# Mixture stages: where norms, gating, reciprocals and scalings are done

**Profiler page.** How to read it: one execution, slowest core, us unless ns; L and a number is a source line. 1 busy time by engine, 2 the same in 40 slices (tenths; PEclk the granted TensorE clock), 3 DMA queues, 4 the chain that set the end, 5 groups by cost and what they waited for, 6 DMA issues and landing times. The chain is left out here.

```text
span 695.4 us, 13155 instructions
## 1 busy us (share of the span) xinstructions
PE 592.2 (85%) x4778; PEld 389.6 (56%) x4778; DVE 486.3 (70%) x1344; ACT 314.1 (45%) x667; POOL 251.9 (36%) x220
## 2 busy tenths in 40 slices
PE   6996858888876989899898999997796979988886
PEld 5675747666642523222586788886332233987553
DVE  1355776757466795888646888587758888955695
ACT  2333625655556534345235655323222438943164
POOL 6757961221002110110156676543311138800150
PEclk9997988989985599999999999998898999999998
DMA  6877622020000200000100000004000010000002
GB/s 186 236 246 190 186 75 80 3 66 0 1 1 0 82 0 1 0 1 0 42 8 8 12 12 8 15 1 119 33 1 0 1 42 1 2 3 2 0 1 62
DMA packets 18944, 30.06 MB, mean 43 GB/s; under 512 B 6466, under 2 KB 15810, under 8 KB 18242
## 3 DMA queue, kind: packets, MB, share of 16 engines
q1 hardware_dynamic: 16322, 19.81, 9.9%
q0 software_dynamic: 2560, 9.44, 4.6%
HBM read 27.26 MB, written 1.05 MB: 41 GB/s over the span
## 5 line engine op out<-in xcount | busy, mean ns | idle before, releaser
L177 POOL TENSOR_TENSOR norm_rstd<-norm_var,minus_half 128x16 f32<-128x16 f32 x16 | 47.0, 2938 | 171.1 <-DVE norm_var L171 171.1
L1417 ACT ACTIVATE m_g<-PS,w_slot 128x512 f32<-128x512 f32 x96 | 60.9, 686 | 88.1 <-PE PS L1468 84.4
L1362 DVE TENSOR_TENSOR m_gw<-m_g,PS 128x512 f32<-128x512 f32 x96 | 60.9, 675 | 16.7 <-PE PS L1476 8.1
L1468 PE MATMUL PS<-m_xT,w_slot 64*128 64x512 f32 x192 | 63.6, 671 | 0.6 <-ACT m_g L1417 0.5
L106 PE MATMUL PS<-w_base 128*128 128x128 f32 x350 | 52.8, 301 | 5.6 <-DMA w_base<-in_w_base 4.2
L1492 PE MATMUL PS<-m_gw,w_slot 128*64 128x512 f32 x192 | 56.2, 655 | 1.2 <-DVE m_gw L1362 1.2
L106 PEld LDWEIGHTS PS<-w_base 128*128 128x128 f32 x350 | 44.1, 155 | 12.9 <-issue 6.0
L1476 PE MATMUL PS<-m_gT,m_sel 48*128 48x512 bf16 x96 | 25.0, 412 | 18.8 <-DVE m_gw L1362 14.9
L147 DVE BATCH_NORM_STATS2 norm_halves<-H 128x6 f32<-128x64 f32 x256 | 34.6, 210 | 3.4 <-PEq L2910 3.1
L1476 PEld LDWEIGHTS PS<-m_gT,m_sel 48*128 48x128 bf16 x96 | 5.8, 94 | 53.3 <-DVE m_gw L1362 41.4
L656 POOL TENSOR_TENSOR rff_routed<-rff_routed,rff_shared 128x2048 f32<-128x2048 f32 x8 | 33.4, 4172 | 5.8 <-DMA rff_routed<-in_routed 5.4
(11 more groups left out here) (341 smaller groups left out, 1496.8 us busy)
## 6 DMA issues: line engine op xcount, KB each, us to landing
rff_routed<-in_routed SPq DMA_DIRECT2D x64, 129.0 KB, 2.5
w_slot<-in_w_rat SPq DMA_DIRECT2D x1, 1525.0 KB, 10.9
w_slot<-in_w_win SPq DMA_DIRECT2D x1, 1378.5 KB, 5.8
w_slot<-in_w_m SPq DMA_DIRECT2D x1, 1329.0 KB, 5.6
w_slot<-in_w_early SPq DMA_DIRECT2D x1, 1100.0 KB, 5.3
rat_inv<-in_rat_taps SPq DMA_DIRECT2D x1, 1024.0 KB, 7.5
rat_hf<-in_rat_taps SPq DMA_DIRECT2D x1, 1024.0 KB, 8.0
out<-H SPq DMA_DIRECT2D x8, 128.0 KB, 2.2
```

What stands on the lines that cost most here:

```text
L177: nc.gpsimd.tensor_tensor(N.rstd[:], N.var[:], C.minus_half[:], ALU.pow).then_inc(S["norm_rstd"], 1)
L1362: nc.vector.tensor_tensor(gw[:, i % 2, half, :], g[:, i % 2, half, :], gate_bank[half], ALU.mult)\
L1417: nc.scalar.activation(g[:, i % 2, half, :], hid_bank[(n - 1) % 3], ACT.Gelu, bias=b1[:, s:s + 1])\
L1468: nc.tensor.matmul(hid_bank[n % 3], w1[lane(half), s, :], pair_of(xT, pair)[lane(half)], start=True, stop=True).then_inc(S["hid_ps"], 1)
```

**Old kernel.**

| what | value |
|---|---|
| time, median of 3 runs | 693.63 us (688.99 to 695.63) |
| the profiled execution, its own time | 697.41 us |
| its span in the profile | 695.4 us |
| TensorE matmul busy | 592.2 us (85%) |
| VectorE busy | 486.3 us (70%) |
| ScalarE busy | 314.1 us (45%) |
| GpSimd busy | 251.9 us (36%) |
| mean granted TensorE clock | 0.914 of full speed |

**Task.**

```
xn = (x - mean) * rsqrt(var + eps) * gamma + beta          # per token, over 64 features
logits = xn @ Wr + br                                      # 8 experts
top_vals, top_idx = top_k(logits, 2);  w = softmax(top_vals)
for e in range(8):
    h = gelu(xn @ W1[e] + b1[e]);  y += (h @ W2[e] + b2[e]) * w_full[..., e]
```

**Patch.**

1. In both mixture stages the subtraction of the mean and the multiplication by the inverse deviation, for the second half and for the next stage's first half, go from VectorE to GpSimd (`norm_apply_pool`).
2. The second half's statistics are taken before the loop: the sums over halves between `gating.second(0)` and `gating.weights(0)`, the small operations behind `split_gates(0)`. The next stage's statistics are taken in the steps 20 to 22 of 32 (10 to 12 of 16).
3. The second half's transposes, logits and gating start earlier in the first mixture (gating in steps 6 to 10, was 10 to 12) and are cut finer in both.
4. Ten of the twenty reciprocals in the first mixture go to the attention stage; two sums of squares go from ahead of the loop into its first two steps.
5. Of the eight scalings in the second mixture, four go to GpSimd, and those left on VectorE stand in steps 0, 1, 14 and 15.

```diff
@@ -197,6 +197,19 @@
 
     norm_centre(nc, v, S, x_of, N, xc)
     norm_scale(nc, v, S, N, xc, xn, it)
+
+
+def norm_apply_pool(nc, pool, S, x_of, N, xc, xn, it):
+
+    pool.wait_ge(S["norm_scaled"], it * 3 + 3)
+    for w in range(W):
+        nc.gpsimd.tensor_tensor(xc[:, w], x_of(w), bcast(N.mean[:, w * G4:(w + 1) * G4], 2, D), ALU.subtract)\
+            .then_inc(S["norm_centred"], 1)
+    pool.wait_ge(S["norm_rstd"], it + 1)
+    for w in range(W):
+        pool.wait_ge(S["norm_centred"], it * W + w + 1)
+        nc.gpsimd.tensor_tensor(xn[:, w], xc[:, w], bcast(N.rstd[:, w * G4:(w + 1) * G4], 2, D), ALU.mult)\
+            .then_inc(S["normed"], 1)
 
 
 def prepare_next(nc, v, H, C, stats, apply):
@@ -1155,12 +1168,15 @@
         ins.then_inc(self.S["gate"], 1)
         self.v.wait_ge(self.S["gate"], it * GATE_STEPS + n)
 
-    def first(self, it, ps, br):
+    def first_best(self, it, ps, br):
         nc, t, e8 = self.nc, self.t, lambda ap: bcast(ap, 2, E8)
         self.done(it, 1, nc.vector.tensor_tensor(t.logit[:], ps, br, ALU.add))
         self.done(it, 2, nc.vector.tensor_reduce(t.m[:], t.logit[:], AX, ALU.max))
         self.done(it, 3, nc.vector.tensor_tensor(t.d[:], t.logit[:], e8(t.m[:]), ALU.subtract))
         self.done(it, 4, nc.vector.scalar_tensor_tensor(t.eq[:], t.d[:], 0.0, self.prio, ALU.is_ge, ALU.mult))
+
+    def first(self, it):
+        nc, t, e8 = self.nc, self.t, lambda ap: bcast(ap, 2, E8)
         self.done(it, 5, nc.vector.tensor_reduce(t.m[:], t.eq[:], AX, ALU.max))
         self.done(it, 6, nc.vector.tensor_tensor(t.first[:], t.eq[:], e8(t.m[:]), ALU.is_equal))
         self.done(it, 7, nc.vector.scalar_tensor_tensor(t.rest[:], t.first[:], -1e30, t.d[:], ALU.mult, ALU.add))
@@ -1186,14 +1202,14 @@
 
 
 class Plan:
-    def __init__(self, stats, apply, turn, copy, logits, gate, parts, expand):
-        self.stats, self.apply, self.turn, self.copy, self.logits, self.gate, self.parts, self.expand = (
-            stats, apply, turn, copy, logits, gate, parts, expand)
+    def __init__(self, turn, copy, logits, gate, parts, expand, pieces):
+        self.turn, self.copy, self.logits, self.gate, self.parts, self.expand, self.pieces = (
+            turn, copy, logits, gate, parts, expand, pieces)
 
 
 AHEAD = {
-    128: Plan(stats=0, apply=2, turn=(5, 7), copy=(6, 8), logits=9, gate=(10, 11, 12), parts=13, expand=(14, 15)),
-    64: Plan(stats=0, apply=1, turn=(2, 3), copy=(3, 4), logits=4, gate=(5, 5, 6), parts=6, expand=(7, 7)),
+    128: Plan(turn=(2, 3), copy=(4, 5), logits=5, gate=(6, 7, 8, 9, 10), parts=11, expand=(13, 14), pieces=(20, 21, 22)),
+    64: Plan(turn=(1, 2), copy=(3, 4), logits=3, gate=(4, 4, 5, 5, 6), parts=6, expand=(7, 7), pieces=(10, 11, 12)),
 }
 
 
@@ -1253,13 +1269,26 @@
                 pool.wait_ge(S["gate"], it * GATE_STEPS + 8)
                 nc.gpsimd.tensor_tensor(t.e[:], C.euler[:], t.m2[:], ALU.pow).then_inc(S["exp"], 1)
 
-            for it in range(ITERS):
-                if it or not N.prepared:
-                    norm_rstd(nc, pool, S, C, N, it)
-                if not again:
-                    add_x(it)
-                exponentials(it)
+            assert N.prepared
+            if not again:
+                add_x(0)
+            exponentials(0)
+            norm_rstd(nc, pool, S, C, N, 1)
+            pool.wait_ge(S["xT_ps"], 2)
+            norm_apply_pool(nc, pool, S, hx(1), N, xc, xn, 1)
+            if not again:
+                add_x(1)
+            exponentials(1)
+            if not again:
+                pool.wait_ge(S["parts"], 10)
+                for s in range(len(M2_SCALES), STEPS):
+                    C.denominators.scale(pool, nc.gpsimd, s)
+            M = C.next_norm
             prepare_next_rstd(nc, pool, C)
+            pool.wait_ge(S["xT_ps"], 4)
+            if not again:
+                pool.wait_ge(S["h_plus_x"], CHUNKS)
+            norm_apply_pool(nc, pool, M.S, hx(0), M, M.xc, M.xn, 0)
 
         @block.vector
         def _(v):
@@ -1267,7 +1296,7 @@
 
             def gate_logits(it):
                 v.wait_ge(S["logit_ps"], it + 1)
-                gating.first(it, ahead_logits.rearrange("p (g e) -> p g e", e=E8), bcast(C[pre + "_br"], 1, W * G4))
+                gating.first_best(it, ahead_logits.rearrange("p (g e) -> p g e", e=E8), bcast(C[pre + "_br"], 1, W * G4))
 
             def split_gates(it):
                 w = t.w[:].rearrange("p (n u) e -> p n (u e)", u=U)
@@ -1293,16 +1322,15 @@
                                             bcast(C["gmask"], 2, P), ALU.mult).then_inc(S["gT"], 1)
 
             def ahead(it, i):
-                if plan.stats == i:
-                    norm_stats(nc, v, S, hx(it), N, it)
-                if plan.apply == i:
-                    norm_apply(nc, v, S, hx(it), N, xc, xn, it)
                 if plan.gate[0] == i:
                     gate_logits(it)
                 if plan.gate[1] == i:
+                    gating.first(it)
+                if plan.gate[2] == i:
                     gating.second(it)
-                if plan.gate[2] == i:
+                if plan.gate[3] == i:
                     gating.weights(it)
+                if plan.gate[4] == i:
                     split_gates(it)
                 for k in range(2):
                     if plan.expand[k] == i:
@@ -1316,12 +1344,9 @@
                 if k < 2:
                     norm_halves(nc, M.S, x, M, 2 * k)
                     norm_halves(nc, M.S, x, M, 2 * k + 1)
-                if k == 1:
+                if k == 2:
+                    v.wait_ge(S["normed"], CHUNKS)
                     norm_sums(nc, v, M.S, M, 0)
-                if k == 2:
-                    norm_centre(nc, v, M.S, x, M, M.xc)
-                if k == 3:
-                    norm_scale(nc, v, M.S, M, M.xc, M.xn, 0)
 
             def add_output(pair):
                 v.wait_ge(S["y_ps"], pair + 1)
@@ -1334,9 +1359,6 @@
             split(S["b2_split"], 0, C[pre + "_b2"], [b2b[:, k, :] for k in range(PARTS)], b2r)
             nc.vector.tensor_copy(identb[:], C["ident"]).then_inc(S["identb"], 1)
             v.wait_ge(S["parts_zero"], 1)
-            if not N.prepared:
-                norm_stats(nc, v, S, hx(0), N, 0)
-                norm_apply(nc, v, S, hx(0), N, xc, xn, 0)
             if again:
                 for s in range(SQUARED_TAIL):
                     C.denominators.add_squares(v, s)
@@ -1344,12 +1366,13 @@
                 for n in range(4 * STEPS - 4, 4 * STEPS - 2):
                     C.denominators.invert(v, n)
             gate_logits(0)
+            gating.first(0)
             gating.second(0)
+            for w in range(W):
+                norm_halves(nc, S, hx(1), N, w)
             gating.weights(0)
             split_gates(0)
-            if again:
-                for s in range(SQUARED_TAIL, STEPS):
-                    C.denominators.add_squares(v, s)
+            norm_sums(nc, v, S, N, 1)
             for k in range(2):
                 expand(0, k)
             for i, (pair, s) in enumerate(steps):
@@ -1363,23 +1386,18 @@
                         .then_inc(S["gw"], 1)
                 if s == 2 and pair >= 1:
                     add_output(pair - 1)
+                if again and i < STEPS - SQUARED_TAIL:
+                    C.denominators.add_squares(v, SQUARED_TAIL + i)
                 if again and i in M1_PIECES:
                     C.denominators.invert(v, M1_PIECES.index(i))
                 if not again and i in M2_PIECES:
                     C.denominators.invert(v, 4 * STEPS - 2 + M2_PIECES.index(i))
                 if not again and i in M2_SCALES:
-                    C.denominators.scale(v, M2_SCALES.index(i))
+                    C.denominators.scale(v, nc.vector, M2_SCALES.index(i))
                 if i < n_round:
                     ahead(1, i)
-                elif again and i == n_round + plan.stats + SL // 2:
-                    v.wait_ge(S["h_new"], 2)
-                    prepare_next(nc, v, H, C, True, False)
-                elif again and i == n_round + plan.apply + SL // 2:
-                    prepare_next(nc, v, H, C, False, True)
-                elif not again and i >= n_round + SL // 2:
-                    prepare_piece(i - n_round - SL // 2)
-            if not again:
-                C.denominators.scale(v, STEPS - 1)
+                if i in plan.pieces:
+                    prepare_piece(plan.pieces.index(i))
             add_output(NP - 1)
             v.wait_ge(S["h_new"], NP)
 
@@ -2022,10 +2040,10 @@
 
 SQUARED_FIRST = 3
 SQUARED_TAIL = 6
-M1_PIECES = (1, 3, 4, 5, 6, 7, 8, 9, 13, 16, 17, 19, 21, 23, 24, 25, 27, 28, 29, 30)
-WIN_PIECES = range(580, 644, 8)
+M1_PIECES = (11, 14, 16, 17, 19, 23, 25, 27, 28, 29)
+WIN_PIECES = (63, 64, 94, 111, 112, 113, 114, 167, 168, 209) + tuple(range(580, 644, 8))
 M2_PIECES = (2, 3)
-M2_SCALES = (4, 8, 9, 10, 12, 14, 15)
+M2_SCALES = (0, 1, 14, 15)
 
 
 class Denominators:
@@ -2080,9 +2098,9 @@
```

(6 more changed lines are left out.)

**Estimate beforehand.** TensorE was taken to pace the mixture loops, losing 18.5 us to VectorE; about 6 of 8.0 us plus 6 of 10.5 us, less 2 us for new waits and contention, gave 10 us: 683.5 us, range 677 to 690 us.

**Outcome.** The edit saved 2.9% of the run time.

The changed kernel takes 674.31 us, the median of four runs (671.63 to 675.17), against 694.63 us (688.99 to 697.06) before, where a fourth run of the kernel before is counted in: a ratio of 0.9709, 95% interval 0.9666 to 0.9752. That is 20.3 us less.

A forecast was written before the change was run, and what follows sets the result against it.

The forecast's parts named there:

- the statistics moved ahead of the loops: Ahead of both mixture loops: the second half's statistics fall into the wait for GpSimd's power, leaving about 0.3 us.
- the ceiling: Both mixtures: TensorE's waits for VectorE, 8.0 us in the first and 10.5 us in the second, 18.5 us within reach.
- waits for the split gates: Second mixture: 3.7 us of TensorE waiting, counted among the 18.5 us the change can reach.
- the finer pieces: Gating in the mixture loops: pieces of 1.3 us beside 1.2 us of products, slightly above a TensorE step.
- The norm passes: Mixture loops: four pairs of centring and scaling leave VectorE, each pair 2.8 us.
- The 2 us for new waits and contention: Both mixtures: GpSimd's chain ending late and VectorE's passes stretching beside it take 2 us off the gain.
- The reciprocals: Attention stage: ten reciprocals of 0.9 us each go into idle time there, priced at 0 to 1 us.
- The clock: Slower case: GpSimd's chain late in both mixtures, granted clock falling with idle time, 701 us; slower by over 1%: 0.05.

**Why the change gained twice what was predicted.**

The main cause: in both mixture loops VectorE's gate products came late because of other work between them, and TensorE, which keeps its order, stopped. The change took 14.5 and 12.7 us of such work out of the two loops and spread the rest, TensorE's loops became 11.1 and 11.3 us shorter, and everything else stayed within what it varies by from run to run. In the second mixture TensorE also spent 10 us less at half its clock, which an estimate below puts at about 2 us. By parts, put back one at a time in the changed kernel, in the first loop: the old gating plan 4.3 us, norms and statistics together 5.1 us, the ten reciprocals 1.0 us, together 10.3 beside 11.1 us. That these nearly add up is in part luck: the changed kernel's profiled execution had lost some 1.5 us of its first loop to a stretch at half clock (245.0 to 248.8 us) that the three others lack, and at equal clock they are 5.8, 6.6 and 2.5 us, more than the whole, so the parts do not add up. In the second loop the same three cost 2.9, 1.1 and 2.1 us, 6.1 of 11.3 us.

**The direction and the place were right.** The forecast was a faster kernel, through waits of TensorE for VectorE in the two loops. It gave 10 us (683.5 us, 677 to 690); the gain was 20.3 us, and 674.31 us lies below the range. That the statistics moved ahead of the loops would cost about nothing there was right too: these stretches have 1.6 and 2.7 us more work of VectorE and are 0.2 and 0.3 us shorter.

**The step that failed is the ceiling.** The prediction took 8.0 us in the first mixture and 10.5 us in the second as all that TensorE loses to VectorE, and then 6 us of each. Measured: 11.1 us in the first loop alone, more than its ceiling, and 20.3 us in all, more than the 18.5 us of both. Of the 10.5 us, 3.7 us were waits for the split gates, and those stood at 3.5 us after: that term gave nothing. The waits for products fell by 6.1 us (8.0 to 1.9) and 3.4 us (6.8 to 3.4), while the loops fell by 11.1 and 11.3 us. The wait rows hold only the time in which TensorE was idle and a release by VectorE ended it. One stop of the kernel before, in TensorE's timeline, shows what they leave out:

```profile
307.78 0.39 PE L1476 MATMUL PS<-m_gT,m_sel 48*128 48x512 bf16 x2
308.01 1.02 PE L1468 MATMUL PS<-m_xT,w_slot 64*128 64x512 f32 x4
308.96 1.08 PE L1492 MATMUL PS<-m_gw,w_slot 128*64 128x512 f32 x4
311.10 0.39 PE L1476 MATMUL PS<-m_gT,m_sel 48*128 48x512 bf16 x1 [1.06 <-DVE m_gw L1362]
311.69 0.39 PE L1476 MATMUL PS<-m_gT,m_sel 48*128 48x512 bf16 x1 [0.21 <-DVE m_gw L1362]
311.69 1.25 PE L1468 MATMUL PS<-m_xT,w_slot 64*128 64x512 f32 x4
312.87 1.08 PE L1492 MATMUL PS<-m_gw,w_slot 128*64 128x512 f32 x4
313.88 0.39 PE L1476 MATMUL PS<-m_gT,m_sel 48*128 48x512 bf16 x2
```

From 307.78 to 313.88 are 6.10 us for two steps; undisturbed they take 4.38 us. The stop cost 1.72 us, and the waits list 1.06 + 0.21 = 1.27 us. The rest is in the busy time, in the hidden matmuls that take 1.25 instead of 1.02 us, and in the overlap lost around the stop (this last part is a difference, 0.2 us, and no row shows it). Over the first loop TensorE's idle time fell by 7.1 us and its busy time by 4.0 us with the same 388 matmuls; over the whole second mixture it was 3.9 and 7.6 us with the same 298, and there a part of the busy time is the clock's. The better ceiling was in the timeline: 96.2 us for 32 steps, against 2.19 us times 32 = 70.1 us plus the transposes, the logits and the bias matmuls.

**Gating was hardly in the sum.** The prediction called the finer pieces slightly more than a TensorE step and credited them nothing of their own. The old placement alone, put back in the changed kernel, costs 4.3 us in the first loop and 2.9 us in the second (681.67 against 674.31 us as a whole), and the new one alone in the old kernel gains 4.0 us in the first loop and 5.5 us in the second mixture. In the kernel before, two products stood 6.7 us apart there; in the changed one the widest gap there is 5.0 us, with the logits in it, and the others stay under 3.9 us.

**The norm passes were priced by themselves, and that was wrong the other way.** 2.8 us per pass off VectorE's loop counted as gain; with the passes alone back on VectorE the kernel took 675.18 us, 0.9 us more, and its two loops 0.1 and 0.4 us more (the first about 1.6 us at equal clock). With the statistics back as well it took 680.92 us, and the first loop was 4.9 us longer than with the passes alone, both at full clock. The statistics were not put back alone. One pass stood just ahead of two steps in which TensorE, with bias matmuls and transposes of its own, takes 2.95 and 3.01 us instead of 2.19 us; there VectorE caught up, and of 2.8 us some 0.6 us were paid. The stop of 1.72 us above is that of a single lump of 3.0 us (statistics) ahead of steps of 2.19 us. These two cases say that the cost of a lump hangs on the steps behind it; and where the statistics stood one or two steps ahead of a pass, the lag of the one was not caught up before the other came.

**The 2 us for new waits and contention did not come.** GpSimd's chain ended in time: no wait of TensorE for its norms appears in either loop, and in the second mixture its last pass ended at 535.7 us, ahead of the stage's last operation on VectorE (538.5 us). Contention was there but small: VectorE's scalings in steps 0 and 1 took 1.34 and 1.58 us beside GpSimd's passes, 1.22 us before, and the four left on VectorE 0.9 us more in all. The Trainium skill, GPSIMD Engine Reference, Specifications, has GpSimd's SBUF interfaces shared with VectorE and names instructions with two SBUF inputs as the ones that collide; the trace agrees, as the products with one PSUM operand kept their 1.28 us.

**The reciprocals were priced rightly.** They were to cost the attention 0 to 1 us. The stage took 137.5 us with them and 137.6 us without; four of them stand where VectorE had waited 4.14 us for GpSimd:

```profile
342.81 3.37 DVE L2099 RECIPROCAL rat_inv<-rat_inv 128x128 f32<-128x128 f32 x4
346.23 1.23 DVE L1740 TENSOR_TENSOR win_qkv<-PS,win_rms 128x1024 f32<-128x1024 f32 x1
```

**The clock was named only as a danger.** It gave time back instead. In the second mixture TensorE spent 27.5 us at half clock before and 17.4 us after (17.0 and 69.0 us at means of 0.76 and 0.86; 16.8 and 57.7 us at 0.86 and 0.89). With transposes put into three waits of the kernel before, and VectorE untouched, that time fell to 13.3 us and the mixture to 83.0 from 86.0 us: 14.2 us less at half clock were worth 3.1 us. By that rate the 10 us less of the change are worth about 2 us, an estimate from these two kernels. The Trainium skill, TensorE: Matmul & The Clock Gate, Terms, takes the penalty as the throttled time times the share of the clock that is missing, which would be 7 us for 14.2 us; here it was 3.1 us, and the measurement decides. TensorE's own matmuls did get 4.8 us shorter, but it then waited longer for VectorE.

**What stays open.** In the second loop the parts put back one at a time make 6.1 of 11.3 us. Some 2 us may be the clock. The last 3 us were not parted: the lower clock falls at different places in each execution (means of 0.89 in the second loop of the changed kernel and of 0.90 to 0.94 in the four that have a part put back), so stage differences there are uncertain by about 1 us, an estimate by the rate of 3.1 us for 14.2. Whether the statistics alone, without the norms, would cost as much was not tried, and the two sums of squares that went into the first two steps of the first loop had no kernel of their own.

**What to carry to other kernels.**

Take the ceiling of what an engine loses to another from the length of its steps against an undisturbed step, not from its list of waits: a stop of 1.27 us in the list cost 1.72 us in the timeline. Where one engine's short products pace another, count its work over two or three steps at a time, and look at what the paced engine has to do of its own in them: a lump of 2.8 us ahead of two long steps cost some 0.6 us, one of 3.0 us ahead of short steps 1.7 us, and lumps of both kinds together made a loop 4.9 us longer than the first kind alone. The widest gap between two products is the first to cut up: that of 6.7 us in the first loop was worth 4 to 6 us. Small independent pieces can go into waits of another stage, where ten of 0.9 us cost nothing. And compare stages at equal clock: a stretch at half clock in one execution hid 1.5 us of each cost here.

**What was not expected of the hardware.**

- In the kernel before, TensorE's clock stood at 0.5 from about 494 to 500 us. The stretch began 1.4 us after the end of a wait of 2.5 us for the split gates, and the matmuls of that stretch took twice as long: the hidden layer's four took 2.31 us instead of 1.02 us. With three waits filled by transposes the time at half clock in this mixture fell from 27.5 to 13.3 us. So a wait can be paid a second time, in another step, though less than in full where TensorE waits again.
- GpSimd's pass of centring for four chunks took 2.33 us while VectorE ran products and reciprocals, 2.78 us beside sums of squares, and 3.31 us beside scalings, and a scaling 2.35 us on it against 1.22 us on VectorE. At about half VectorE's rate for the scalings it could still take them, as it had been idle: no wait of TensorE for it appeared.
